# Splitting the key weights and last context rows at the end of the query stage, and the order of the first batch of cross-attention

### What is the reference?

```python
def _L0_xattn_ref(hidden_states, encoder_hidden_states, Wq, Wk, Wv, Wo, gq, gk):
    ...
    q = (hidden_states @ Wq).reshape(B, Sq, H, D)
    k = (encoder_hidden_states @ Wk).reshape(B, Skv, H, D)
    v = (encoder_hidden_states @ Wv).reshape(B, Skv, H, D)
    q = rmsnorm(q, gq)
    k = rmsnorm(k, gk)
    scores = jnp.einsum('bqhd,bkhd->bhqk', q, k) * scale
    attn = jax.nn.softmax(scores, axis=-1)
    out = jnp.einsum('bhqk,bkhd->bqhd', attn, v)
    ...
x = x + _L0_xattn_ref(_layernorm(x, axis=-1), ctx_1024, ...)
x = x + _L0_attn_ref(_layernorm(x, axis=-1), ...)
x = x + _L0_ffn_ref(_layernorm(x, axis=-1), ...)
```

### What does the change do?

The plain key weights and the last rows are loaded and split in `queries`: four loads after its first block, one split on ScalarE and one on VectorE after each step of its last block, and the last rows (loaded twice side by side instead of padded with zeros) before VectorE's last read-out. The halves live in memory that spans both stages. The wait for the stored scores moves from the end of `queries` to just before the first load of them in `attend`. In `attend`, TensorE turns the last factors after six of the first batch's eight key units; VectorE splits the first queries and the last context rows amid the sums of the first batch, after the last keys' sums; GpSimd subtracts the first context before it clears and fills, and the first queries' low half comes after the last keys' root. Left out below are the signatures, the allocation of semaphores and one line of the load of the value weights.

```diff
@@ -170,6 +175,15 @@
                 return piece[k % 2][:, :].rearrange("p (c n) -> p c n", c=MC)
             return piece[k % 2][:, :]
 
+
+        KN = wk.shape[1] // BANK
+        wk_rows = wk.rearrange("(c p) (j n) -> j p c n", p=P, n=BANK)
+        keys_raw = [p[:, j * CC * BANK:(j + 1) * CC * BANK].rearrange("p (c n) -> p c n", c=CC)
+                    for p in piece for j in range(2)]
+        last_raw = piece[0][:, 0:CC * P].rearrange("p (c b) -> p c b", c=CC)
+
+        def keys_half(n, which):
+            return keys_hl[which][:, :, n * BANK:(n + 1) * BANK]
 
         def step_before(i, n, first):
             if n >= 1:
@@ -224,11 +238,18 @@
                             store(i, n - 2)
                         elif not first:
                             store(i - 1, n + HG - 2)
+                    if first:
+                        sp.wait_ge(w_lo, PIECES)
+                        for n in range(KN):
+                            sp.dma_start(keys_raw[n], wk_rows[n]).then_inc(keys_in, 16)
+                    if last:
+                        sp.wait_ge(keys_lo, KN)
+                        for j in range(P // B):
+                            sp.dma_start(last_raw[:, :, j * B:(j + 1) * B],
+                                         last_t.rearrange("(c p) b -> p c b", p=P)).then_inc(last_in, 16)
                 each_block(sp, block_of)
                 store(BLOCKS - 1, HG - 2)
                 store(BLOCKS - 1, HG - 1)
-                for s in stored:
-                    sp.wait_ge(s, 16 * CC * BLOCKS * HG // 2)
 
             def norm_stats(dve, i):
                 for t in range(T):
@@ -376,6 +397,10 @@
                         if through:
                             read_out(*through, 2 * j)
 
+                def keys_high(n):
+                    act.wait_ge(keys_in, 16 * KN)
+                    act.activation(keys_half(n, 0), keys_raw[n], ACT.Copy).then_inc(keys_hi, 1)
+
                 x_high(0, True)
 
                 def block_of(i, first, last):
@@ -387,6 +412,8 @@
                         if n == HG - 1 and not last:
                             x_high(i + 1, False)
                         turn_and_read_out(step_before(i, n, first), step_before_that(i, n, first))
+                        if last:
+                            keys_high(n)
                 each_block(act, block_of)
                 turn_and_read_out((BLOCKS - 1, HG - 1, False), (BLOCKS - 1, HG - 2, False))
                 turn_and_read_out(None, (BLOCKS - 1, HG - 1, False))
@@ -451,6 +478,11 @@
                         if turned:
                             q_low(*turned, j)
 
+                def keys_low(n):
+                    dve.wait_ge(keys_hi, n + 1)
+                    dve.tensor_tensor(keys_half(n, 1), keys_raw[n], keys_half(n, 0).bitcast(F32),
+                                      ALU.subtract).then_inc(keys_lo, 1)
+
                 x_low(0)
 
                 def block_of(i, first, last):
@@ -467,8 +499,15 @@
                         if n == 1 and not last:
                             dve.wait_ge(xt_ready, T * (i + 1))
                             norm_apply(dve, i + 1)
+                        if last:
+                            keys_low(n)
                 each_block(dve, block_of)
                 turn_and_read_out((BLOCKS - 1, HG - 1, False), (BLOCKS - 1, HG - 2, False))
+                dve.wait_ge(last_in, 16 * P // B)
+                dve.tensor_copy(last_hl[0][:, :, :], last_raw).then_inc(last_hi, 1)
+                dve.wait_ge(last_hi, 1)
+                dve.tensor_tensor(last_hl[1][:, :, :], last_raw, last_hl[0][:, :, :].bitcast(F32),
+                                  ALU.subtract).then_inc(last_lo, 1)
                 turn_and_read_out(None, (BLOCKS - 1, HG - 1, False))
 
             @block.gpsimd
...
@@ -518,7 +557,9 @@
     SPARE = SP2
     ROLES = 3
     FIRST = 8
-    wk_rows, wv_rows = [w.rearrange("(c p) (j n) -> j p c n", p=P, n=BANK) for w in (wk, wv)]
+    QUERIES_STORED = 16 * CC * (B // 8) * HG // 2
+    LAST_AT = 6
+    wv_rows = wv.rearrange("(c p) (j n) -> j p c n", p=P, n=BANK)
     UB = u_in[0].shape[1]
     first_values = values_scratch[0:UB].rearrange("b p c h q -> p b c (h q)")
 
@@ -529,9 +570,6 @@
     with ExitStack() as stack:
         mem = Memory(nc, stack, "a")
         piece = [mem.sbuf(f"piece{i}", [P, CC, BANK]) for i in range(KN)]
-        wk_hl = mem.pair("wk", [P, CC, HD])
-        last_in = mem.sbuf("last_in", [P, CC, P])
-        last_hl = mem.pair("last", [P, CC, P])
         ctx_t_in = [mem.sbuf(f"ctx_t_in{i}", [P, CC, SP2]) for i in range(2)]
         ctx_t_hl = [mem.pair(f"ctx_t{i}", [P, CC, SP2]) for i in range(2)]
         rows_in = [mem.sbuf(f"rows_in{i}", [P, ST, C]) for i in range(2)]
...
@@ -685,13 +716,10 @@
                     sp.dma_start(values_scratch[2 * i + k].rearrange("p c h q -> p c (h q)"),
                                  out_sb[k % 2][:, :, :]).then_inc(stored[k % 2], 16)
 
-                sp.dma_start(piece[0][:, :, :], wk_rows[0]).then_inc(piece_in[0], 16)
-                sp.wait_ge(padded, 1)
-                sp.dma_start(last_in[:, :, 0:B], last_t.rearrange("(c p) b -> p c b", p=P)).then_inc(last_loaded, 16)
-                for n in range(1, KN):
-                    sp.dma_start(piece[n][:, :, :], wk_rows[n]).then_inc(piece_in[n], 16)
                 load_ctx_t(0, 0)
                 load_ctx_t(0, 1)
+                for s in queries_stored:
+                    sp.wait_ge(s, QUERIES_STORED)
                 load_q(0, 0)
                 sp.dma_start(last_rows[:, :], ctx_last.rearrange("b a c -> b (a c)")).then_inc(last_rows_in, 16)
                 load_q(0, 1)
@@ -713,7 +741,6 @@
                     if within(i, k + 3):
                         load_ctx_t(i, k + 3)
                     if isinstance(i, int) and i == B // 2 - 1 and k == 0:
-                        sp.wait_ge(wk_lo, KN)
                         for n in range(KN):
                             sp.dma_start(piece[n][:, :, :], wv_rows[n]).then_inc(wv_in, 16)
...
@@ -810,11 +837,9 @@
                         pe.matmul(ps_turn[c][:, :], row_parts[k % 2][:, c * P:(c + 1) * P], prob_parts[:, :],
                                   start=False, stop=True).then_inc(out_ready, 1)
 
-                pe.wait_ge(last_lo, 1)
                 for n in range(KN):
-                    pe.wait_ge(wk_lo, n + 1)
                     last_keys(n)
-                keys(0, 0, range(UNITS))
+                keys(0, 0, range(LAST_AT))
                 pe.wait_ge(keys_root, 1)
                 pe.transpose(ps_scores[0:H, HG - 1, SPARE:SPARE + P], last_rstd[:, :],
                              ident[:, :]).then_inc(turned, 1)
@@ -824,6 +849,7 @@
                     done = pe.matmul(ps_turn[0][:, g * P:(g + 1) * P], spread[:, g, :], turned_parts[:, 0:P],
                                      start=True, stop=True)
                 done.then_inc(last_turned, 1)
+                keys(0, 0, range(LAST_AT, UNITS))
                 pe.wait_ge(last_kept, 1)
                 scores(0, 0)
                 by_pairs(pe, one, 1)
@@ -884,12 +910,8 @@
                     out_copy(i, k, 0)
 
                 for n in range(KN):
-                    act.wait_ge(piece_in[n], 16)
-                    act.activation(wk_hl[0][:, :, n * BANK:(n + 1) * BANK], piece[n][:, :, :],
-                                   ACT.Copy).then_inc(wk_hi, 1)
-                for n in range(KN):
                     square(n, n % 2, n < 2)
-                squares(0, 0, range(UNITS))
+                squares(0, 0, range(LAST_AT))
                 act.wait_ge(parts_cleared, 2)
                 act.wait_ge(turned, 1)
                 act.activation(turned_parts[0:H, 0:P], ps_scores[0:H, HG - 1, SPARE:SPARE + P],
@@ -897,6 +919,7 @@
                 act.wait_ge(last_turned, 1)
                 act.activation(last_factor[:, :, :], ps_turn[0][:, :].rearrange("p (g b) -> p g b", g=HG),
                                ACT.Copy).then_inc(last_kept, 1)
+                squares(0, 0, range(LAST_AT, UNITS))
                 act.wait_ge(roles_made, 1)
                 by_pairs(act, one, 1)
                 out_copy(B // 2 - 1, 1, 1)
@@ -995,24 +1018,8 @@
                         dve.tensor_tensor(columns(wv_hl[1], n), piece[n][:, :, :], columns(wv_hl[0], n).bitcast(F32),
                                           ALU.subtract).then_inc(wv_lo, 1)
 
-                dve.wait_ge(last_loaded, 16)
-                dve.tensor_copy(last_hl[0][:, :, :], last_in[:, :, :]).then_inc(last_hi, 1)
-                dve.wait_ge(last_hi, 1)
-                dve.tensor_tensor(last_hl[1][:, :, :], last_in[:, :, :], last_hl[0][:, :, :].bitcast(F32),
-                                  ALU.subtract).then_inc(last_lo, 1)
-                for n in range(KN):
-                    dve.wait_ge(wk_hi, n + 1)
-                    dve.tensor_tensor(wk_hl[1][:, :, n * BANK:(n + 1) * BANK], piece[n][:, :, :],
```

(68 more changed lines are left out.)

### What does the profiler show before the change?

The page is one execution under the profiler, slowest core; times in us unless marked ns, Lnnn a source line. Parts: engine busy times, 40 slices in busy tenths (PEclk is TensorE's granted clock), DMA queues, the critical chain, the costliest instruction groups (busy, mean ns, idle before and its releaser), DMA issues. The chain is left out here.

```text
span 2472.9 us, 43627 instructions
## 1 busy us (share of the span) xinstructions
PE 2317.6 (94%) x13811; PEld 1994.1 (81%) x13811; DVE 1546.6 (63%) x3993; ACT 1156.7 (47%) x2266; POOL 1118.0 (45%) x961
## 2 busy tenths in 40 slices
PE   6999969999999999999999999889998997858997
PEld 5888858888888888888888888678887886647986
DVE  6555555666666666666666666654444766575674
ACT  4333334555555555555555555543332443214664
POOL 3444435665666666666666666400001111124775
PEclk9999989999999999999999999989998999878999
DMA  4434341222222222222222222375451000644665
GB/s 151 122 119 121 117 155 61 91 77 77 90 90 77 77 90 90 77 77 90 90 77 77 90 90 77 120 218 138 129 152 60 1 1 1 209 153 81 112 115 85
DMA packets 212745, 242.68 MB, mean 98 GB/s; under 512 B 11200, under 2 KB 162752, under 8 KB 211392
## 3 DMA queue, kind: packets, MB, share of 16 engines
q1 hardware_dynamic: 202368, 217.59, 28.0%
q0 software_dynamic: 10304, 24.12, 5.7%
HBM read 153.39 MB, written 88.28 MB: 98 GB/s over the span
## 5 line engine op out<-in xcount | busy, mean ns | idle before, releaser
L907 DVE TENSOR_REDUCE a_k_ms<-a_k_sq 128x4 f32<-128x512 f32 x512 | 344.3, 683 | 137.9 <-ACT a_k_sq L837 136.3
L837 ACT ACTIVATE a_k_sq<-a_ps_keys 128x512 f32<-128x512 f32 x516 | 307.7, 596 | 255.9 <-PE a_ps_keys L23 208.2
L21 PE MATMUL a_ps_keys<-a_wk_hi,a_ctx_t_hi 128*128 128x512 f32 x1024 | 411.5, 402 | 5.8 <-ACT a_k_sq L837 5.8
L23 PE MATMUL a_ps_keys<-a_wk_hi,a_ctx_t_lo 128*128 128x512 f32 x1024 | 405.7, 396 | 0.0
L22 PE MATMUL a_ps_keys<-a_wk_lo,a_ctx_t_hi 128*128 128x512 f32 x1024 | 403.9, 394 | 0.0
L1064 POOL TENSOR_TENSOR a_k_rstd<-a_k_var,all_minus_half 128x16 f32<-128x16 f32 x128 | 372.0, 2906 | 10.4
L1043 POOL TENSOR_TENSOR a_q_lo<-a_q_in,a_q_hi 128x1024 fp32r<-128x1024 f32 x64 | 161.2, 2519 | 258.8 <-DVE a_q_hi L951 258.8
L21 PEld LDWEIGHTS a_ps_keys<-a_wk_hi,a_ctx_t_hi 128*128 128x128 f32 x1024 | 192.9, 188 | 47.2 <-issue 6.2
L23 PEld LDWEIGHTS a_ps_keys<-a_wk_hi,a_ctx_t_lo 128*128 128x128 f32 x1024 | 192.7, 188 | 46.4
L22 PEld LDWEIGHTS a_ps_keys<-a_wk_lo,a_ctx_t_hi 128*128 128x128 f32 x1024 | 194.1, 190 | 40.3
L849 ACT ACTIVATE kept_x_res<-a_ps_turn 128x512 f32<-128x512 f32 x128 | 74.9, 585 | 238.2 <-PE a_ps_turn L810 238.2
(11 more groups left out here) (308 smaller groups left out, 6632.5 us busy)
## 6 DMA issues: line engine op xcount, KB each, us to landing
scores_scratch<-q_staged SPq DMA_DIRECT2D x64, 512.0 KB, 4.1
a_q_in<-scores_scratch SPq DMA_DIRECT2D x64, 512.0 KB, 3.4
values_scratch<-kept_x_res SPq DMA_DIRECT2D x64, 512.0 KB, 3.0
ahead_u_in<-values_scratch SPq DMA_DIRECT2D x64, 512.0 KB, 5.2
a_ctx_t_in<-in_ctx_t SPq DMA_DIRECT2D x64, 258.0 KB, 3.5
a_rows_in<-in_ctx_rows SPq DMA_DIRECT2D x64, 256.0 KB, 3.2
all_raw<-in_experts SPq DMA_DIRECT2D x8, 1473.5 KB
q_x_in<-in_x SPq DMA_DIRECT2D x8, 512.0 KB, 5.6
```

The lines of the kernel that those rows point to most:

```text
L21: pe.matmul(out, left_hi, right_hi, start=first, stop=False)
L23: return pe.matmul(out, left_lo, right_hi, start=False, stop=last)
L837: act.activation(k_sq[place][:, :], ps_keys[place][:, :], ACT.Square, scale=float(P) ** -0.5).then_inc(keys_squared, 1)
L907: dve.tensor_reduce(out, k_sq[place][:, :].rearrange("p (h d) -> p h d", h=4), AX_X, ALU.add).then_inc(keys_summed, 1)
```

### How fast was the old version?

| what | value |
|---|---|
| median of 3 runs | 2478.09 us (2475.31 to 2478.51) |
| the profiled execution's own time | 2474.6 us |
| its span | 2472.9 us |
| TensorE matmul busy | 2317.6 us (94%) |
| VectorE busy | 1546.6 us (63%) |
| ScalarE busy | 1156.7 us (47%) |
| GpSimd busy | 1118.0 us (45%) |
| mean granted TensorE clock | 0.968 |

### What was predicted before the run?

Between the last query blocks and cross-attention, VectorE's splits ahead of the sums that free the squares were taken as the limit, not TensorE. 12 + 1.5 - 2.5 = 11 us saved gave 2467 us, range 2461 to 2474.

### Did it help?

The edit hardly moved the run time (-0.28%).

The changed kernel takes 2469.72 us (median of 9, 2466.22 to 2474.29), the one before 2477.05 us (median of 9, 2474.74 to 2478.51): ratio 0.9972, interval 0.9963 to 0.9982, so 0.28% faster. The profiled execution took 2466.93 us, with a span of 2464.9 us. That is 8.0 us under the span of before.

A forecast was written before the change was run, and what follows sets the result against it.

The forecast's parts named there:

- 2.5 us charged for added work: Deducted from the saving: VectorE's last-row splits between the sums, about 1.5 us, and key splits in the last query block, up to 1.
- The main cause: Between the stages, load and split of the weights (348.73 to 355.78) leave the path; part of 12 us earlier context keys.
- Dropping the wait for the stored scores: Before the next stage's first load, the landing of stored scores leaves the path, about 4 us; context lands near 350, at worst 351.
- The chain to the context keys: Subtraction 1.5, clears and fills 3.5, spread copy, sum and square about 2 us: context keys near 357.5 instead of 369.62.
- The factors amid the keys: In the first batch, last factors move amid the keys: of 3 us before the scores, about 1.5 count as saved.
- VectorE's last-row splits amid the sums: In the first batch, VectorE's last-row splits between the sums take back about 1.5 us.
- The query stage: In the last query block, the added key splits take back up to 1 us.
- Nothing gave it back later: After the first batch's start, nothing gives back the 11 us, as TensorE sets the pace there.
- The strongest counter-case: Last query block stalls, spread fills come later, the stage loses more than it saves: 2480 us; chance of slower 0.03.

### Why was the prediction right, and which terms were off?

The forecast was 2467 us, 11 us faster, range 2461 to 2474. Measured: 2469.72 us, 7.3 us faster by the medians (2477.05 before). Time and direction hold; about a third of the 11 us did not come. In the profiled executions the first batch's factors were turned 7.4 us earlier: the context keys started 8.8 us earlier instead of 12, the moved factors and the clock behind them cost 1.4 us instead of saving 1.5, and of the 2.5 us charged for added work nothing came on top, as the later end of the query stage is in the 8.8 us already. So two misses in one direction were partly made up for by charges that turned out unneeded, which is luck.

**The main cause.** The load and split of the key weights and last rows no longer stand between the stages. Before, TensorE waited 13.93 us for the first split weights, and VectorE could take up the last keys' sums, which free the squares and so let the context keys start, only at 368.10 us. With that part of the change alone, old waits and old orders kept, the stretch from the last query copy to the first context keys shrank from 42.04 to 34.58 us (31.56 with the whole change), that to the first batch's turned factors from 62.17 to 55.49 us, and the kernel took 2470.73 us (ratio 0.9968, 0.9954 to 0.9982).

**Dropping the wait for the stored scores.** The forecast gave it about 4 us of earlier issue and let the context land about 5.2 us after its issue, 6.0 at worst. The first is right: 5.07 us between the last store's issue and the first load became 0.95. The landing came near its worst case: the context was cast 5.89 us after its issue. With the wait put back alone, the load goes 4.16 us later but is followed by the cast after 4.54 us, so only 3.1 us reach the context keys, and the kernel takes 2472.84 us.

**The chain to the context keys.** That it would run over GpSimd's spread fills was right: clears and fills took 3.49 us (353.90 to 357.39; forecast 3.5). With the fills ahead of the first context's subtraction the keys started 2.0 us sooner behind the context's issue, and the kernel took 2464.90 us. The size was off: forecast start 357.5 us, measured 360.82. Of the 3.3 us missing, 1.7 lie in the query stage, whose end came later (below), and 1.1 in the spread copy, which took 1.49 us instead of the 0.41 of before, beside a GpSimd subtraction that ran from 357.36 to 358.63. The remaining half microsecond is not pinned to one link; the context's later landing is a part of it.

**The factors amid the keys: the step that failed.** Turning the last factors between two of the first batch's key units was to save 1.5 us: I counted the 3 us between last key unit and first scores as saved when the exchange moves, less the root. But TensorE takes its matmuls in the order of the program, and waits 1.70 us for the exchange there too; from the sixth key unit's last matmul (371.50) to the next unit's first (374.18) 2.68 us pass where matmuls follow each other in 0.23. Behind the keys the exchange and the scores cover the 2.90 us root of the first batch; with the exchange amid the keys TensorE waits 1.74 us for that root, and saves only a wait of 0.69. With the exchange put back behind the keys, first context key to turned factors took 20.17 us instead of 21.53 (20.13 before), and the kernel 2466.31 us. About 1.0 us of the difference is the move and 0.4 us the clock, at half for 13 of the first keys' matmuls instead of 11. So the term had the wrong sign, and this stretch holds 2.9 us of the sum's error.

**VectorE's last-row splits amid the sums** were charged 1.5 us. They took 0.60 and 0.41 us, and the sums after each still followed a square that they waited for, so they cost nothing. But nor did the move earn much: with the old order on VectorE alone the context keys started 0.6 us later and the factors were turned 0.2 us later.

**The query stage** was charged up to 1 us for the splits in its last block. That block got no longer: the last query copies of both kernels stay 1.63 to 1.68 us apart from 295 us on. The distance is older. 1.3 us of it stand by 70 us and are within what executions differ by: kernels with the same query stage issued their first store from 45.89 to 47.42 us. Another half microsecond appears between 72 and 80 us, after the four loads of the key weights (issued 60.03 to 64.19), and 0.4 to 0.7 us in all six kernels with these loads; from the first store to the last query copy it was 281.6 us before and 281.8 to 282.4 in these six. That the loads cause it is an inference, no run took them out.

**Nothing gave it back later** as far as the loads of the value weights: they were issued 1183.23 us after the first turned factors before, and 1183.25 after. From the last query copy to those factors the kernel gained 9.1 us; some of the distance to the measured 7.3 is the half microsecond above, the rest lies within the scatter (the interval of the ratio is 4.5 to 9.2 us).

The strongest counter-case, a stall of the last query block, did not come.

### What carries over to other kernels?

Read which engine's queue the releasing instruction stands in, not just the wait: here one engine's list of small preparations held the matmuls, and shortening it by the heavy entries gave most of the gain, while reordering light ones was worth 0.6 us on VectorE and 2.0 on GpSimd, until another link was the last. Work that is moved between matmuls of an engine that runs in order still stops it if it contains a round trip to other engines; look at what the round trip covers where it is now. And when a barrier's wait is dropped, count what the transfers behind it lose beside those in front: here 1.35 of 4.16 us, from issue to cast.

### What did the runs show of the hardware?

Casts on VectorE stretch beside GpSimd. The cast of 128x516 took 0.43 us when GpSimd was idle, and 3.08 us when it began 0.17 us after a GpSimd subtraction that clears followed without a gap; it ended at 355.92, 0.27 us after the clears had (355.65). It took 2.57 us with fewer clears behind the subtraction, and 3.11 us with VectorE's splits in their old place. In the kernel in which only the splits of weights and last rows are moved, where nothing follows the subtraction at once, the cast began 0.17 us after it as well and took 1.41 us, 0.29 us past the subtraction's end:

```profile
355.83 1.29 POOL L1068 TENSOR_TENSOR a_ctx_t_lo<-a_ctx_t_in,a_ctx_t_hi 128x516 fp32r<-128x516 f32 x1 [1.72 <-DVE a_ctx_t_hi L980]
```

With the wait for the stored scores put back, it ended amid the clears, after 1.90 us. The Trainium skill, "SBUF — State Buffer", section "Who interferes with whom", states that casts whose operands meet its conditions can enter a mode in which VectorE needs the port pair that it shares with GpSimd, and that whoever comes first holds it for the whole instruction. The 1.41 us agree with this; that a cast outlasted a subtraction and the clears behind it agrees in kind, and goes beyond one instruction.

TensorE's clock fell in the waits: the granted clock is 0.50 in the changed kernel from 360 to 365 us, behind the 7.46 us wait, which is the 1.2 GHz level, and full again by 370 us.

```profile
355.00:360.00 5.00, 0.00 (x0) 0.00 (x0) 3.46 (x8) 0.00 (x0) 3.33 (x5) 0.60 0.22 61
360.00:365.00 5.00, 4.18 (x10) 3.34 (x11) 3.06 (x5) 1.79 (x3) 2.85 (x2) 0.50 0.00 0
365.00:370.00 5.00, 5.00 (x20) 4.01 (x20) 2.19 (x5) 1.79 (x3) 3.00 (x2) 0.87 0.00 0
370.00:375.00 5.00, 3.30 (x18) 2.48 (x17) 2.44 (x5) 1.94 (x4) 3.23 (x2) 1.00 0.18 41
```

(Columns: window, length, busy of TensorE, its weight loads, VectorE, ScalarE, GpSimd with counts, granted clock, DMA share, GB/s.) It fell before the change as well, behind 5.82 us. It fell also without a long wait: in two kernels a second time after the exchange for the factors (behind waits of 1.70 and 0.69 us, in the scores, with only the splits moved; behind a wait of 1.70 us, in the keys, with the wait for the stored scores put back), which cost about 1.5 us each. It was no limit for the last keys: after the same wait of 2.80 us these began at half clock in the changed kernel and at full clock with the factors behind the keys, and the context keys started 31.56 us after the last query copy in both.
